# A two-layer graph network: the first layer's node features are transposed into SBUF early, and the second layer's sums are cleared later

**Profiler page.** The page is one execution under the profiler, slowest core; times in us unless marked ns, Lnnn a source line. Parts: engine busy times, 40 slices in busy tenths (PEclk is TensorE's granted clock), DMA queues, the critical chain, the costliest instruction groups (busy, mean ns, idle before and its releaser), DMA issues.

```text
span 3900.2 us, 84037 instructions
## 1 busy us (share of the span) xinstructions
PE 2627.7 (67%) x15146; PEld 2208.1 (57%) x15147; DVE 1200.1 (31%) x3246; ACT 689.2 (18%) x1357; POOL 2902.1 (74%) x3129
## 2 busy tenths in 40 slices
PE   4655555555555555555568888888788887878786
PEld 3433333433333333333357777778777777777686
DVE  4332222222222222232433233223332322332232
ACT  3111111111111111111331211111111111211111
POOL 7777777777777777777567777777777777777775
PEclk8777777777777877777667777777777777777777
DMA  3222222222222222222232222222222222222221
GB/s 75 58 57 58 56 56 56 58 56 56 57 57 57 56 56 58 56 58 56 72 87 55 53 51 56 52 52 54 54 52 52 54 54 52 52 54 54 53 55 41
DMA packets 200127, 220.02 MB, mean 56 GB/s; under 512 B 85244, under 2 KB 151094, under 8 KB 200094
## 3 DMA queue, kind: packets, MB, share of 16 engines
q0 software_dynamic: 97216, 149.52, 17.9%
q1 hardware_dynamic: 91902, 68.03, 6.2%
q10 hardware_dynamic: 10976, 2.13, 0.3%
HBM read 209.77 MB, written 9.60 MB: 56 GB/s over the span
## 4 chain that ended last, share of the span: by engine, by line
POOL 63%; issue 24%; SPq 4%; PE 3%; DMA 2%; ACTq 2%; DVE 1%; POOLq 1%; ACT 0%; DVEq 0%
POOL g L573 62%; SPq L375 3%; ACTq L375 1%; DMA g<-in_x_dram,idx 1%; SPq L373 1%; PE bank L685 1%; PE bank L663 1%; DMA x_rows<-shared_f 0%; PE bank L654 0%; PE bank L674 0%; POOLq L571 0%; ACTq L373 0%; POOLq L566 0%; ACT shared L917 0%; SPq L446 0%
## 5 line engine op out<-in xcount | busy, mean ns | idle before, releaser
L573 POOL DMA_INDIRECT g<-in_x_dram,idx x1519 | 1434.6, 944 | 466.6 <-issue 461.7
L573 POOL DMA_INDIRECT g<-x_rows,idx x1519 | 1433.4, 944 | 466.5 <-issue 465.6
L1108 DVE TENSOR_TENSOR g<-bank,g 128x384 f32<-128x384 f32 x686 | 381.0, 556 | 1924.5 <-DMA g<-x_rows,idx 925.3
L685 PE MATMUL bank<-onehot,g 128*96 128x96 f32 x6272 | 813.5, 301 | 7.8 <-DVE spare L1091 4.8
L685 PEld LDWEIGHTS bank<-onehot,g 128*96 128x96 f32 x6272 | 808.8, 219 | 12.0 <-issue 8.8
L674 PE MATMUL bank<-V_s,hT 97*128 97x96 f32 x3136 | 526.6, 326 | 365.6 <-DVE g L1108 205.3
L653 PE MATMUL bank<-be_rows,pick 128*128 128x384 bf16 x392 | 173.0, 441 | 825.6 <-ACT eaT L814 549.7
L674 PEld LDWEIGHTS bank<-V_s,hT 97*128 97x128 f32 x3136 | 481.2, 235 | 412.3 <-DVE g L1108 244.1
L653 PEld LDWEIGHTS bank<-be_rows,pick 128*128 128x128 bf16 x392 | 42.1, 107 | 1010.5 <-issue 523.7
L814 ACT COPY eaT<-bank 128x256 f32<-128x256 f32 (+1 forms) x392 | 145.5, 371 | 2318.4 <-issue 1349.6
L663 PE MATMUL bank<-eaT,V_pad 68*96 68x128 f32 x3136 | 544.5, 348 | 0.5 <-ACT eaT L814 0.5
(11 more groups left out here) (99 smaller groups left out, 836.3 us busy)
## 6 DMA issues: line engine op xcount, KB each, us to landing
gx<-in_x_dram SPq DMA_DIRECT2D x3528, 0.4 KB
gx<-x_rows SPq DMA_DIRECT2D x3528, 0.4 KB
gx<-in_x_dram ACTq DMA_DIRECT2D x2744, 0.4 KB
gx<-x_rows ACTq DMA_DIRECT2D x2744, 0.4 KB
ea<-in_edge_attr_dram SPq DMA_DIRECT2D x196, 128.0 KB
g<-in_x_dram,idx POOLq DMA_INDIRECT x1519
g<-x_rows,idx POOLq DMA_INDIRECT x1519
ea<-in_edge_attr_dram SPq DMA_DIRECT2D x196, 68.0 KB
```

The source lines that it names most:

```text
L573: nc.gpsimd.indirect_dma_start(out=g[:, u, j * D:(j + 1) * D], out_offset=None, in_=table[:, :], in_offset=bass.IndirectOffsetOnAxis(ap=id ...
L685: last = nc.tensor.matmul(ps_agg[0:D, 0:WINDOW], g[:, u, j * D:(j + 1) * D], of[:, j, :], start=(j == 0), stop=(j == TILES - 1))
L1108: nc.vector.tensor_tensor(half, ps_feat[h][:, 0:HALF * D], half, op).then_inc(joined, 1)
```

**Old kernel.**

| what | value |
|---|---|
| median of 3 runs | 3910.69 us |
| profiled execution, its own time | 3902.39 us |
| its span in the trace | 3900.2 us |
| GpSimd busy | 2902.1 us (74%) |
| TensorE matmuls busy | 2627.7 us (67%) |
| VectorE busy | 1200.1 us (31%) |
| ScalarE busy | 689.2 us (18%) |
| mean busy share of the DMA engines | two to three tenths in every slice but the last |

**Computes.**

```python
# layer 0
msg  = relu(x[src] + edge_attr_32 @ We + be)
aggr = segment_sum(msg, dst)
h    = relu((x + aggr) @ W1 + b1) @ W2 + b2
h    = batch_norm(h) * gamma + beta          # over all nodes
x1   = norm(x + relu(h))
# layer 1
w    = relu(edge_attr_17 @ V1.T + c1) @ V2.T + c2
agg  = segment_sum(w * x1[src], dst)
out  = norm(x1 + relu(x1 @ Ws.T + bs + agg @ Wn.T + bn))
```

**Change tried.**

`x` is no longer loaded and transposed chunk by chunk in layer 0. SyncE loads all of it in 13 loads of 8 tiles of 128 rows, into five slots: the first five ahead of the first single-row copies, and the others in rounds 1 to 3. TensorE transposes the 98 tiles in 25 groups of four, two groups behind the aggregation of each of the first 13 blocks, and ScalarE copies each group from PSUM into `xT`, which takes the place of `aggB`. The dense step of layer 0 no longer adds: W1 is multiplied by `xT` and by `aggA`, both into one PSUM bank. ScalarE no longer clears `aggB` at the start; it does so behind the last layer norm of layer 0, and VectorE waits for that before layer 1. The first four rounds of layer 0 are unrolled on SyncE, TensorE and ScalarE. In both layers TensorE now transposes the edge features of a later block behind the aggregation instead of ahead of it. (Left out below: new semaphores, and the renamed arguments' other uses.)

```diff
@@ -73,6 +73,12 @@
+    XT_TILES = -(-N // P)
+    XT_GROUPS = -(-XT_TILES // HALF)
+    XT_ROUNDS = -(-XT_GROUPS // (2 * RING))
+    XT_LOAD = TILES
+    XT_LOADS = -(-XT_TILES // XT_LOAD)
+    XT_SLOTS = 5
@@ -137,6 +144,7 @@
         shared_f = sb("shared_f", [P, 4 * BLOCK])
+        xs = shared[:, 0:XT_SLOTS * XT_LOAD * D].rearrange("p (v j d) -> p v j d", v=XT_SLOTS, j=XT_LOAD)
         rowsf = shared_f[:, :].rearrange("p (n b) -> p n b", n=4)
@@ -156,6 +164,7 @@
         aggB = spare[0:D, :]
+        xT = aggB
         row_tbl = spare[D:D + 1, 0:ROUNDS * P].bitcast(i32)
@@ -427,6 +441,21 @@
+            def load_x(k):
+                if k >= XT_SLOTS:
+                    sp.wait_ge(xs_turned, 2 * (k - XT_SLOTS + 1))
+                else:
+                    sp.wait_ge(rows_cast, 4)
+                    sp.wait_ge(row_src_cast, 2)
+                n0 = k * XT_LOAD * P
+                full = min(XT_LOAD, (N - n0) // P)
+                sp.dma_start(xs[:, k % XT_SLOTS, 0:full, :],
+                             x[n0:n0 + full * P, :].rearrange("(j p) d -> p j d", p=P)).then_inc(xs_in[k % XT_SLOTS], 16)
+                rest = min(N, n0 + XT_LOAD * P) - n0 - full * P
+                if rest:
+                    sp.dma_start(xs[0:rest, k % XT_SLOTS, full, :], x[N - rest:N, :]).then_inc(xs_in[k % XT_SLOTS], 16)
@@ -474,14 +503,19 @@
                                 release_if_stored()
+                        if layer == 0 and isinstance(t, int) and XT_SLOTS <= t * RING + u - 1 < XT_LOADS:
+                            load_x(t * RING + u - 1)
                     if layer == 0 and isinstance(t, int) and t == 0:
+                        for k in range(XT_SLOTS):
+                            load_x(k)
                         sp.wait_ge(meta_set, 3)
                         sp.wait_ge(row_tbl_in, 32)
-                    rounds.load(t, META_DUE)
-                    sp.reg_mov(loaded, rounds.chunk)
-                    with sp.If(rounds.due() >= rounds.next_chunk() + 1):
-                        load(rounds.due_chunk())
-                        rounds.chunk_done()
+                    if layer:
+                        rounds.load(t, META_DUE)
+                        sp.reg_mov(loaded, rounds.chunk)
+                        with sp.If(rounds.due() >= rounds.next_chunk() + 1):
+                            load(rounds.due_chunk())
+                            rounds.chunk_done()
                     single.issue(table_bytes, layer, t, 0)
@@ -492,8 +526,10 @@
-                one_round(0)
-                with sp.Fori(1, ROUNDS - 1) as t:
+                first = 1 if layer else XT_ROUNDS
+                for t in range(first):
+                    one_round(t)
+                with sp.Fori(first, ROUNDS - 1) as t:
                     one_round(t)
@@ -694,22 +729,40 @@
-            def chunk_turn(layer, n):
-                pe.wait_ge(ck_rows_in, n * 32 + 32)
+            def turn_x(n):
+                k, half = n // 2, n % 2
+                tiles = range(n * HALF, min((n + 1) * HALF, XT_TILES))
+                pe.wait_ge(xs_in[k % XT_SLOTS], 16 * (k // XT_SLOTS + 1) + 16 * ((k + 1) * XT_LOAD * P > N))
+                if n >= 2:
+                    pe.wait_ge(xT_ready, n - 1)
+                for j, tile in enumerate(tiles):
+                    rows = min(P, N - tile * P)
+                    last = nc.tensor.transpose(ps_xT[half][0:D, j * P:j * P + rows],
+                                               xs[0:rows, k % XT_SLOTS, half * HALF + j, :], ident[0:rows, 0:rows])
+                last.then_inc(xs_turned, 1)
+            def chunk_turn(layer, c, n):
+                pe.wait_ge(ck_rows_in, c * 32 + 32)
                 pe.wait_ge(ck_out_ready, n + 1)
...
-            def chunk_first_product(layer, c, n):
-                pe.wait_ge(ck_in_ready, n + 1)
+            def chunk_first_product(layer, c, n, groups=XT_GROUPS):
...
                 pe.wait_ge(ck_mid_ready, n + 1)
                 if layer == 0:
-                    nc.tensor.matmul(to, W1_s[:, :], ck_in[:, :], start=True, stop=True).then_inc(ck_mid_made, 1)
+                    pe.wait_ge(xT_ready, groups)
+                    pe.wait_ge(ck_out_ready, n + 1)
+                    nc.tensor.matmul(to, W1_s[:, :], xT[:, chunk_cols(c)], start=True, stop=False)
+                    nc.tensor.matmul(to, W1_s[:, :], aggA[:, chunk_cols(c)], start=False, stop=True).then_inc(ck_mid_made, 1)
                 else:
+                    pe.wait_ge(ck_in_ready, c + 1)
                     nc.tensor.matmul(to, Wn_s[:, :], aggB[:, chunk_cols(c)], start=True, stop=False)
@@ -750,30 +803,38 @@
                         s = t * RING + (u + layer * BLOCKS)
-                        for n in range(1, ahead + 2):
+                        for n in range(1, ahead + 1):
                             stage_of(t, u, n)
                         aggregate(u, s, *rounds.reach(u), messages_ready)
-                        if u < 3:
+                        stage_of(t, u, ahead + 1)
+                        if layer == 0 and isinstance(t, int):
+                            for n in range(2 * (t * RING + u), min(2 * (t * RING + u + 1), XT_GROUPS)):
+                                turn_x(n)
+                        if u in ((1, 2), (0, 1, 2))[layer]:
                             with pe.If(rounds.due() >= rounds.next_chunk() + 1):
...
                                 if u == 0:
-                                    chunk_turn(layer, n)
+                                    chunk_turn(layer, c, n)
                                 if u == 1:
-                                    chunk_first_product(layer, c, n)
+                                    chunk_first_product(layer, c, n, t + 1 if isinstance(t, int) and t < XT_ROUNDS else XT_GROUPS)
                                 if u == 2:
...
-                with pe.Fori(0, ROUNDS - 1) as t:
+                first = 0 if layer else XT_ROUNDS
+                for t in range(first):
+                    one_round(t)
+                with pe.Fori(first, ROUNDS - 1) as t:
                     one_round(t)
...
                         n = c + layer * CHUNKS
-                        chunk_turn(layer, n)
+                        if layer:
+                            chunk_turn(layer, c, n)
                         chunk_first_product(layer, c, n)
@@ -802,7 +863,6 @@
             nc.scalar.memzero(aggA[:, :]).then_inc(tables_zeroed, 1)
-            nc.scalar.memzero(aggB[:, :]).then_inc(tables_zeroed, 1)
             act.wait_ge(consts_set, 10)
@@ -813,13 +873,19 @@
+            def keep_x(n):
+                size = min(HALF * P, N - n * HALF * P)
+                act.wait_ge(xs_turned, n + 1)
+                nc.scalar.copy(xT[:, n * HALF * P:n * HALF * P + size], ps_xT[n % 2][0:D, 0:size]).then_inc(xT_ready, 1)
...
-            def input1(n):
-                act.wait_ge(ck_turned, n + 1)
+            def input1(c, n):
+                act.wait_ge(ck_turned, c + 1)
@@ -872,8 +938,13 @@
-                one_round(0)
-                with act.Fori(1, ROUNDS - 1) as t:
+                        if layer == 0 and isinstance(t, int):
+                            for n in range(2 * (t * RING + u), min(2 * (t * RING + u + 1), XT_GROUPS)):
+                                keep_x(n)
+                first = 1 if layer else XT_ROUNDS
+                for t in range(first):
+                    one_round(t)
+                with act.Fori(first, ROUNDS - 1) as t:
@@ -936,9 +1007,11 @@
+            act.wait_ge(ck_mid_made, CHUNKS + 1)
+            nc.scalar.memzero(aggB).then_inc(aggB_zeroed, 1)
...
-            edges(1, x1, 3, turned1, hidden_units, {1: lambda c, n: input1(n), 2: lambda c, n: hidden1(n), 3: lambda c, n: deviations1(c)})
+            edges(1, x1, 3, turned1, hidden_units, {1: lambda c, n: input1(c, n), 2: lambda c, n: hidden1(n), 3: lambda c, n: deviations1(c)})
@@ -1022,18 +1095,9 @@
             nc.vector.tensor_copy(be_rows[0:3, :], be_left[:, 2, :]).then_inc(be_split, 1)
-            dve.wait_ge(tables_zeroed, 4)
+            dve.wait_ge(tables_zeroed, 3)
             dve.wait_ge(meta_set, 3)
             rounds = Rounds(dve, "dve", META_DUE + 1)
-            def input0(c, n):
-                dve.wait_ge(ck_turned, n + 1)
-                dve.wait_ge(ck_mid_made, n + 1)
-                nc.vector.tensor_tensor(ck_in[:, :].rearrange("d (p k) -> d k p", k=KN),
-                                        ps_ck[0:D, 0:CHUNK].rearrange("d (k p) -> d k p", k=KN),
-                                        aggA[:, chunk_cols(c)].rearrange("d (p k) -> d k p", k=KN),
-                                        ALU.add).then_inc(ck_in_ready, 1)
@@ -1168,7 +1232,7 @@
-            edges(0, ALU.add, {1: (input0,), 3: (result0,)})
+            edges(0, ALU.add, {3: (result0,)})
@@ -1233,6 +1297,7 @@
+            dve.wait_ge(aggB_zeroed, 1)
             edges(1, ALU.mult, {3: (result1, normalized1)})
```

(11 more changed lines are left out.)

**Outcome.** The kernel now needs 1.1% more time.

The changed kernel took 3959.23 us (median) against 3911.01 us for the kernel before; the ratio is 1.0111, 95% interval 1.0097 to 1.0125. The runs of the changed kernel scatter from 3931 to 3964 us, those of the kernel before from 3903 to 3912 us; one run of 8401 us is disturbed and left out. The time is outside the range of the prediction, 3906 to 3923 us.

A forecast was written before the change was run, and what follows sets the result against it. The prediction took GpSimd's gathers to bound the kernel, about 3800 us of the 3900.2 us span. Its sum was 3911 - 0.5 (last chunk) + 1.5 (clearing) + 2 (start), about 3914 us, range 3906 to 3923.

The forecast's parts named there:

- Only the stretches where the gathers stand still can move.: Whole kernel: work taken off inside the loop brings nothing; only the first blocks and the gap between the layers can move.
- the transposes of x: Layer 0: the later transposes fall into TensorE's idle time; no time was put on them.
- The late clearing of aggB: Start of layer 1: ScalarE's pipeline starts about 6 us later, the seventh block's gather waits, a loss of 1 to 2 us.
- The loads of x and ScalarE's PSUM copies at the start: Start of layer 0: five loads and two PSUM copies ahead of single-row copies delay the seventh block's gather, 1 to 4 us more.
- The shorter last chunk: Between the layers: two products of 4.0 us replace transpose, addition and first product, 4.3 us, and small gaps; gains 0.3 to 0.7 us.

**Why the prediction was wrong.**

The main cause of the 1.1% is one moved line: TensorE transposes the edge features of a later block behind the aggregation instead of ahead of it. With this line alone in the kernel before, the time was 3949.99 us against 3903.29 us, ratio 1.0113; with this line alone undone in the changed kernel, it was 3904.15 us against 3903.29 us, ratio 1.0002.

- **"Only the stretches where the gathers stand still can move."** This is the step that failed: all of the change's work inside the edge loop was put at nothing, because GpSimd's gathers bound the kernel before, at 1.25 us each and with no stop in layer 1. In the changed kernel GpSimd stood still at the start of 29 of the 196 blocks of layer 1, and the time from its first to its last gather there grew by 47.5 us. In layer 1 TensorE is busy about 80% of the time (966.5 us of the 1200 us from 2600 to 3800 us), and for each block ScalarE must copy the turned edge features (0.37 us) and make hT, the hidden units of the edges (1.26 us). In the old order both could begin while the aggregation ran (1.5 to 2.8 us). In the new order they begin when it is over, and TensorE waited for hT 128 times in some 170 blocks, 156.1 us or 1.2 us each on average, between 2100 and 3800 us, where before it waited 26 times, 50.4 us. The profile's chain of work that ended last, followed back from the last instruction, shows the pace leaving GpSimd: its share of the span fell from 63% to 32%, TensorE's rose from 3% to 30% and that of ScalarE's issuing from 2% to 12%. In layer 0, where TensorE was busy 55% of the time, the same moved line cost under 2 us.
- **The order of TensorE's work wasn't in the sum at all.** The diff shows it as two lines, and the prediction names the loads, the transposes of x, the products and the clearing only. The question to ask of a moved instruction is who waits for it. ScalarE does, and its program is in order: behind the copy that now waits for the aggregation stand hT, the square root of the chunk's variances and 56 single-row copies of 0.32 us a round. VectorE's waits for those copies rose from 28.1 to 244.4 us, and for the root from 47.2 to 149.2 us. The Trainium skill, "PSUM — Partial Sum Buffer", section "Engine vs sequencer instructions", states that ScalarE's queue is strictly first in, first out; the trace agrees, with a square root of 0.30 us that ran behind 20 issues, after 7.22 us in which ScalarE computed nothing.
- **The clock fell as well.** Behind an idle time of 6.38 us TensorE went on for 10 us at a granted clock of 0.50, the lower of its two levels (1.2 and 2.4 GHz); from 2600 to 3800 us the mean granted clock was 0.75 before and 0.71 after. The kernel with the moved line alone had 0.73 there, so the lower clock came with the moved line. What share of the loss it carries isn't measured. The Trainium skill, "TensorE: Matmul & The Clock Gate", section "What's actually happening", says that the lower level is the default and that activity releases it; that the clock was at its lower level behind the idle time here is in line with that.
- **The loss is not one wait that can be moved away.** With hT made ahead of the copy of the edge features, half came back (3926.33 us, ratio 1.0054). With the square root ahead of the single-row copies, nothing did (3951.11 us), since TensorE's waits for hT rose to 289.4 us. With the last 16 single-row copies of a round ahead of the copy of the edge features, the kernel took 4218.81 us. How the loss divides among these paths stays open.
- **The late clearing of aggB, put at 1 to 2 us.** The mechanism was right and the size too large. ScalarE had been free 6.4 us before its first copy of layer 1, where the prediction took 5. Moved alone in the kernel before, the clearing delayed this copy by 4.1 us against the gathers (forecast: 6), the aggregation that frees the seventh block's slot ended at 2040.2 us, just ahead of the gather due at 2041.1 us, and the time did not move (ratio 1.0001). With everything but the moved line the seventh block stopped for 0.35 us, and for 3.3 us with the moved line too.
- **The loads of x and ScalarE's PSUM copies at the start, put at 1 to 4 us.** The loads did what was forecast. The first five held SyncE for 6.04 us, its first single-row copies began at 30.0 us and not at 27.4 us, and VectorE could take up the first block's worth of them at 63.6 us and not at 61.7 us (in the other kernels with these loads at 63.6 to 64.0, in the other two without them at 62.7 and 62.9). The stops in layer 0 were 5.7 us and not 2.3 us; one trace of each kernel gives 5.0 to 6.5 us in the five kernels with these loads and 2.3 to 4.2 us in the three without. ScalarE's PSUM copies cost nothing here: the second part of its share began at 45.65 us, and at 45.53 us before. The transposes of x did fall into TensorE's idle time, as forecast: behind the eighth block GpSimd had no stop in layer 0.
- **The shorter last chunk, put at 0.3 to 0.7 us gained.** The 4.3 us that the prediction gives for the old chain already hold the gaps (the three instructions alone are 4.1 us), so its own sum gives 0.3 us and not up to 0.7. The transpose and the addition are gone. From the start of the first to the end of the second the two products took 1.9 us in the changed kernel, at full clock, and 3.6 us at the lower clock in the kernel with the moved line undone; of the five kernels that have them, two ran them at full clock and three at the lower. With everything but the moved line the kernel is no faster (ratio 1.0002), so the gain is lost in the measurement.

Everything but the moved line is worth nothing that can be measured: a ratio of 1.0002, which is 3912 us on the scale of the first measurement. The prediction of 3914 us was right for that part of the change, and for that part alone.

**What to carry to other kernels.**

In a software pipeline, a moved line is a change of its own: list who waits for its result and what lies behind that wait in the other engine's program, even where the move looks like tidying. An engine that is busy 80% and is off the path has little room: here waits of 1.2 us on average in three of four blocks, at 9.7 us a block, came with its step onto the path, and at 55% busy the same move cost next to nothing. An engine that issues many small copies in line with arithmetic passes each delay on to all of them, and moving the issues about only chooses who waits.

**What the runs showed of the hardware.**

- 36 single-row copies issued by ScalarE in one stretch took 13.91 us of its time, 0.39 us each, and 20 took 6.35 us, 0.32 us each; nothing else ran on ScalarE meanwhile.
- Loading 393 KB in rows of 384 bytes took SyncE 0.42 us to issue (median), and landed after 5.0 us (median, 4.0 to 6.5 us), beside the gathers. Five such loads in a row took it 6.04 us, 1.2 us each, and what stood behind them in its program came 2.6 us later than before.
- TensorE's time for one aggregation was 1.52 us at a granted clock of 1.00 and 2.77 us at 0.50. The kernels with the new order varied by 7 to 33 us from run to run, the others by 2 to 9 us.
